# Attention pipeline of an adaLN block: row placing split over two iterations, TensorE products moved one or two steps, head pairs alternating with the batch

## What was changed

VectorE's placing of a batch's rows is cut in two. The ranks and the running count stay at step 10; the other eight small operations (weights, positions, token numbers) move into steps 0 to 2 of the next iteration. All of the routing that stood at steps 6, 7, 8 stands at 7 and 8; the division moves from step 8 to 9 and the first normalisation from 9 to 8. On TensorE, the products with V move from steps 1, 2, 8 and 9 to 2, 4, 9 and 10, the router's logits from 5 to 6, the transposes of the output from 7 to 8, and those of the divided output from 10 to 11. GpSimd sends the rows later in its list, and begins with the low half of the weights. The pair of heads that comes first alternates with the parity of the batch, so that in one step the scores by query (batch i+1) and by key (batch i) mostly use different row groups.

```diff
+        def pair_of(b, half):
+            return (b + half) % PAIRS
 # GpSimd
-                if sending:
-                    send_rows(bz, 0)
+                if s1: ...  # low half of the weights
                 if routing: ...  # residual
-                if s1: ...  # low half of the weights
                 if sending:
-                    send_rows(bz, 1)
+                    send_rows(bz, 0)
...
                 if sending:
-                    send_rows(bz, 2)
+                    send_rows(bz, 1)
                 if routing: ...  # rms
                 if sending:
+                    send_rows(bz, 2)
                     send_rows(bz, 3)
 # ScalarE
                     if closing:
-                        if k == 4:
+                        if k == 5:
                             act.wait_ge(probs_used, HG * 2 * (ba + 1))
 # VectorE
-                        if k == 9:
+                        if k == 8:
                             normed(bn, vecn, pooln, mv0, rstd0, xhat0)
-                    if closing and k == 8:
+                    if closing and k == 9:
                         divide(ba)
                     if placing:
-                        if k in (6, 7, 8):
-                            route(bs, k - 6)
-                        place(bs, k)
+                        if k == 7:
+                            route(bs, 0)
+                            route(bs, 1)
+                        if k == 8:
+                            route(bs, 2)
+                        if k == 10:
+                            place(bs)
+                    if sending and k < 3:
+                        place_rows(i - 4, k)
 # TensorE
-                pair, c, js = BY_QUERY[u]
+                half, c, js = BY_QUERY[u]
+                pair = pair_of(b, half)
...
-                pair, j0 = k // 6, k // 3 % 2 * 2
+                pair, j0 = pair_of(b, k // 6), k // 3 % 2 * 2
...
-                    if closing and k == 1:
+                    if closing and k == 2:
                         values(ba, 1, (0,))
-                    if closing and k == 2:
+                    if closing and k == 4:
                         values(ba, 1, (1, 2, 3))
-                    if placing and k == 5:
+                    if placing and k == 6:
                         ...  # logits
-                    if closing and k == 7:
+                    if closing and k == 8:
                         out_rows(ba)
-                    if s2 and k == 8:
+                    if s2 and k == 9:
                         values(i, 0, (0,))
-                    if s2 and k == 9:
+                    if s2 and k == 10:
                         values(i, 0, (1, 2, 3))
-                    if closing and k == 10:
+                    if closing and k == 11:
                         ...  # transposes of the divided output
```

More of the change, by code:

```diff
@@ L280, in build @@
         pe_rank = steps("pe_rank", "ranks")
-        vec_place = steps("vec_place", "rank filled den w1 at w2 pos_f pos_i tok tok_on")
+        vec_place = steps("vec_place", "rank filled den at w1 pos_f tok w2 pos_i tok_on")
         sent = [sem("sent0"), sem("sent1")]
@@ L408, in place_max @@
             def place_max(b, half):
+                pair = pair_of(b, half)
                 sp.wait_ge(max_turned, 2 * b + half + 1)
                 for c in range(NC):
-                    to = qk_t[2 * SLOT * half + 3 * DK + c:2 * SLOT * half + 2 * SLOT:SLOT, b % 3, 0:HG, :]
+                    to = qk_t[2 * SLOT * pair + 3 * DK + c:2 * SLOT * pair + 2 * SLOT:SLOT, b % 3, 0:HG, :]
                     for n in range(2):
                         at = ROW * c + SLOT * n
-                        sp.dma_start(to[:, :, at:at + SLOT], nmax_t[SLOT * n + 3 * DK + c:P:ROW, b % 2, half]).then_inc(max_in[half][b % 2], 16)
+                        sp.dma_start(to[:, :, at:at + SLOT], nmax_t[SLOT * n + 3 * DK + c:P:ROW, b % 2, pair]).then_inc(max_in[half][b % 2], 16)
             pipeline(iteration)
@@ L472, in send_rows @@
                 s, k = n // K, n % K
-                pool.wait_ge(vec_place.sem, vec_place.after(b, "tok"))
+                pool.wait_ge(vec_place.sem, vec_place.after(b, "pos_i"))
                 pool.wait_ge(act_place.sem, act_place.after(b, "copy"))
@@ L480, in iteration @@
                 bn, b0, b1, bb, bs, bz = i + 3, i + 2, i + 1, i - 2, i - 3, i - 4
-                if sending:
-                    send_rows(bz, 0)
+                if s1:
+                    at = slice(CHUNK * b1, CHUNK * b1 + CHUNK)
+                    pool.wait_ge(act0.sem, act0.after(b1, "w_hi"))
+                    nc.gpsimd.tensor_tensor(we_lo[:, :, at], wstage[:, b1 % 2], we_hi[:, :, at], ALU.subtract).then_inc(low_weights, 1)
                 if routing:
@@ L507, in iteration @@
                     add_turned(b0, 1)
-                if s0:
-                    low_queries(b0, 0)
                 if routing:
@@ L515, in iteration @@
                 if s0:
+                    low_queries(b0, 0)
                     low_keys(b0, 0)
@@ L789, in max_of @@
             def max_of(b, u):
-                pair, c, js = BY_QUERY[u]
-                seg = ROW * (c + 1)
+                half, c, js = BY_QUERY[u]
+                pair, seg = pair_of(b, half), ROW * (c + 1)
                 vec.wait_ge(rows_ready, NQ * b + u + 1)
@@ L803, in turn_max @@
                     vec.wait_ge(max_in[half][b % 2], 16 * 2 * NC * (b // 2))
-                nc.vector.transpose(nmax_t[:, b % 2, half].rearrange("p j w -> p (j w)"), nmax[:, half].rearrange("p j w -> p (j w)")).then_inc(max_turned, 1)
+                pair = pair_of(b, half)
+                nc.vector.transpose(nmax_t[:, b % 2, pair].rearrange("p j w -> p (j w)"), nmax[:, pair].rearrange("p j w -> p (j w)")).then_inc(max_turned, 1)
             def divide(b):
@@ L853, in route, with place, place_rows @@
                     nc.vector.tensor_tensor(gap[:], top[:, :, 1], top[:, :, 0], ALU.subtract).then_inc(vec3c.sem, 1)
-            def place(b, k):
-                to_send = send[:, b % 2]
[L858 to L864, removed]
+            def place(b):
+                vec.wait_ge(pe_rank.sem, pe_rank.after(b, "ranks"))
+                nc.vector.tensor_tensor(rank[:], chain_a[:, 0:NS * E].rearrange("p (s e) -> p s e", e=E),
+                                        filled[:].unsqueeze(1).broadcast_to([P, NS, E]), ALU.add).then_inc(vec_place.sem, 1)
+                vec.wait_ge(vec_place.sem, vec_place.after(b, "rank"))
+                nc.vector.tensor_tensor(filled[:], filled[:], chain_a[:, NS * E:(NS + 1) * E], ALU.add).then_inc(vec_place.sem, 1)
+            def place_rows(b, k):
+                to_send = send[:, b % 2]
+                if k == 0:
                     vec.wait_ge(gap_exp, b + 1)
                     nc.vector.tensor_scalar(den[:], egap[:], 1.0, None, ALU.add).then_inc(vec_place.sem, 1)
-                if k == 11:
-                    vec.wait_ge(vec_place.sem, vec_place.after(b, "den"))
+                    nc.vector.tensor_tensor(at_e[:], chosen[:], rank[:].unsqueeze(2).broadcast_to([P, NS, K, E]), ALU.mult).then_inc(vec_place.sem, 1)
+                if k == 1:
+                    vec.wait_ge(vec_place.sem, vec_place.after(b, "at"))
                     if due(b // 2):
@@ L872, in place @@
                     nc.vector.reciprocal(to_send[:, 0, :, W_WGT], den[:]).then_inc(vec_place.sem, 1)
-                    nc.vector.tensor_tensor(at_e[:], chosen[:], rank[:].unsqueeze(2).broadcast_to([P, NS, K, E]), ALU.mult).then_inc(vec_place.sem, 1)
-                if k == 11:
-                    vec.wait_ge(vec_place.sem, vec_place.after(b, "at"))
+                    nc.vector.tensor_reduce(pos_f[:], at_e[:], AX.X, ALU.add).then_inc(vec_place.sem, 1)
+                    nc.vector.tensor_copy(to_send[:, :, :, W_IDX].bitcast(I32), tok[:]).then_inc(vec_place.sem, 1)
+                if k == 2:
+                    vec.wait_ge(vec_place.sem, vec_place.after(b, "tok"))
                     nc.vector.tensor_tensor(to_send[:, 1, :, W_WGT], to_send[:, 0, :, W_WGT], egap[:], ALU.mult).then_inc(vec_place.sem, 1)
-                    nc.vector.tensor_reduce(pos_f[:], at_e[:], AX.X, ALU.add).then_inc(vec_place.sem, 1)
-                if k == 11:
-                    vec.wait_ge(vec_place.sem, vec_place.after(b, "pos_f"))
                     nc.vector.tensor_copy(pos_i[:, b % 2], pos_f[:]).then_inc(vec_place.sem, 1)
-                    nc.vector.tensor_copy(to_send[:, :, :, W_IDX].bitcast(I32), tok[:]).then_inc(vec_place.sem, 1)
-                if k == 11:
-                    vec.wait_ge(vec_place.sem, vec_place.after(b, "tok"))
                     nc.vector.tensor_scalar(tok[:], tok[:], float(S * K), None, ALU.add).then_inc(vec_place.sem, 1)
@@ L1130, in scores_by_key @@
             def scores_by_key(b, k):
-                pair, j0 = k // 6, k // 3 % 2 * 2
+                pair, j0 = pair_of(b, k // 6), k // 3 % 2 * 2
                 if k % 6 == 0:
```

(11 more changed lines are left out.)

## The program it belongs to

```python
mod = (silu(c) @ wmod).reshape(16, 6, 1, 128); sa, ca, ga, sb, cb, gb = ...
h = layernorm(x) * (1 + ca) + sa                    # x: 16 batches x 256 tokens x 128
Q, K = rope(h @ W_Q.T), rope(h @ W_K.T); V = h @ W_V.T     # 16 heads of 8
attn = softmax(causal(Q @ K.T / sqrt(8)))
x = x + ga * ((attn @ V) @ W_O.T)
h = layernorm(x) * (1 + cb) + sb
xn = rmsnorm(h) * ln_w; logits = xn @ Wg + bg       # 8 experts, top 2 of them
x = x + gb * sum_over_top2(weight * expert(xn))     # 4096 tokens
```

## The kernel as it stood

| | before |
|---|---|
| median of 3 runs | 599.16 us (597.77 to 606.77) |
| profiled execution, its own time | 593.0 us |
| its span | 591.2 us |
| TensorE busy (share of the span) | 487.1 us (82%) |
| VectorE busy | 419.5 us (71%) |
| ScalarE busy | 370.7 us (63%) |
| GpSimd busy | 325.9 us (55%) |
| mean granted clock of TensorE, 100 to 140 us | 1.00 |
| 140 to 180 us | 0.91 |
| 180 to 300 us | 0.83 |
| 300 to 320 us | 1.00 |

### Its profile

How to read it: one execution, slowest core, us unless ns; L and a number is a source line. 1 busy time by engine, 2 the same in 40 slices (tenths; PEclk the granted TensorE clock), 3 DMA queues, 4 the chain that set the end, 5 groups by cost and what they waited for, 6 DMA issues and landing times.

```text
span 591.2 us, 20014 instructions
## 1 busy us (share of the span) xinstructions
PE 487.1 (82%) x6425; PEld 360.9 (61%) x6426; DVE 419.5 (71%) x1378; ACT 370.7 (63%) x916; POOL 325.9 (55%) x469
## 2 busy tenths in 40 slices
PE   4789999999999999999899821599999999999400
PEld 2446666666665666666566521498888888888400
DVE  4564578898867867876788566277777777777466
ACT  2344567777666755766676622388888889898500
POOL 3423235677866766676676777034555455545553
PEclk9999999999977977887799965699999999999955
DMA  8301011121122112202201133312212221121076
GB/s 228 93 28 37 11 48 48 52 61 35 43 65 61 34 39 60 61 11 65 62 28 34 61 88 98 76 39 54 67 51 56 56 53 50 52 55 47 19 237 189
DMA packets 46920, 37.74 MB, mean 64 GB/s; under 512 B 9234, under 2 KB 41573, under 8 KB 46848
## 3 DMA queue, kind: packets, MB, share of 16 engines
q1 hardware_dynamic: 36288, 25.05, 15.5%
q0 software_dynamic: 4544, 8.54, 4.5%
q10 hardware_dynamic: 6016, 3.21, 1.9%
HBM read 24.77 MB, written 12.78 MB: 64 GB/s over the span
## 4 chain that ended last, share of the span: by engine, by line
PE 48%; DVE 23%; issue 9%; ACT 8%; DMA 5%; POOL 3%; SPq 3%; DVEq 1%; ACTq 1%; POOLq 0%
PE bank L1121 5%; PE bank L1162 5%; DVE nmax L797 4%; PE bank L1308 4%; PE bank L1141 4%; PE bank L1310 4%; PE bank L1309 4%; PE bank L1128 4%; PE bank L1329 3%; PE bank L1089 3%; PE bank L1330 2%; ACT qk_t L668 2%; PE bank L1104 2%; PE bank L1331 2%; DVE probs L1023 2%
## 5 line engine op out<-in xcount | busy, mean ns | idle before, releaser
L797 DVE TENSOR_REDUCE nmax<-bank 128x2 f16<-128x384 f32 (+1 forms) x192 | 115.2, 603 | 67.8 <-PE bank L1128 67.5
L609 ACT ACTIVATE probs<-bank 128x512 f32<-128x512 f32 (+1 forms) x192 | 100.6, 525 | 80.2 <-PE bank L1153 74.7
L561 POOL DMA_INDIRECT expert_outs<-probs,number_of x78 | 78.5, 1006 | 94.0 <-ACT probs L697 79.3
L1023 DVE SCALAR_TENSOR_TENSOR probs<-bank,b_sb,probs 128x256 f32<-128x256 f32 x156 | 71.7, 480 | 51.6 <-ACT probs L708 50.9
L1121 PE MATMUL bank<-qk_t 24*64 24x64 f16 (+3 forms) x1024 | 79.2, 260 | 14.1 <-ACT qk_t L668 7.5
L1308 PE MATMUL bank<-xt,we_hi 128*128 128x256 f16 x312 | 85.9, 275 | 3.0 <-DVE probs L1023 1.3
L1309 PE MATMUL bank<-xt,we_hi 128*128 128x256 f16 x312 | 85.8, 275 | 0.0
L1310 PE MATMUL bank<-xt,we_lo 128*128 128x256 f16 x312 | 85.8, 275 | 0.0
L476 POOL DMA_INDIRECT expert_rows<-send,pos_i x64 | 65.7, 1026 | 22.2 <-DVE tok L884 12.3
L688 ACT ACTIVATE hh<-probs 128x256 f16<-128x256 f32 x156 | 64.2, 411 | 20.4 <-DVE probs L1023 18.2
L1141 PE MATMUL bank<-qk_t 32*64 32x256 f16 (+3 forms) x1024 | 75.1, 248 | 2.2 <-DMA qk_t<-nmax_t 2.2
(11 more groups left out here) (157 smaller groups left out, 1079.5 us busy)
## 6 DMA issues: line engine op xcount, KB each, us to landing
g_in<-expert_rows SPq DMA_DIRECT2D x39, 132.0 KB
qk_t<-nmax_t SPq DMA_DIRECT2D x256, 0.5 KB
mod_b<-mod_rows SPq DMA_DIRECT2D x16, 256.0 KB
we_lo<-expert_outs SPq DMA_DIRECT2D x16, 256.0 KB, 3.6
wstage<-in_L_ffn_W1a_dram SPq DMA_DIRECT2D x16, 128.0 KB
wstage<-in_L_ffn_W1b_dram SPq DMA_DIRECT2D x16, 128.0 KB
wstage<-in_L_ffn_W_dram SPq DMA_DIRECT2D x16, 128.0 KB
out_dram<-we_lo ACTq DMA_DIRECT2D x16, 128.0 KB, 3.5
```

The costliest lines, as they stand in the source:

```text
L561: pool.indirect_dma_start(out=outs, out_offset=bass.IndirectOffsetOnAxis(ap=number_of[:, r, s:s + 1], axis=0), in_=y_sb[:, r, s, :], in_of ...
L609: nc.scalar.activation(probs[:, k // 3, first:end], col_bank[k % 2][:, 0:end - first], ACT.Exp, scale=SM_SCALE).then_inc(probs_ready, 1)
L797: nc.vector.tensor_reduce(nmax[:, pair, js[0]:js[-1] + 1, 3 * DK + c], scores, AX.X, ALU.max, negate=True).then_inc(max_ready, 1)
L1023: nc.vector.scalar_tensor_tensor(out=h32[:, f], in0=banks[f][:, TS:2 * TS], scalar=b1_sb[:, 1, bass.ds(e * FB + f, 1)], in1=silu_a[:, f], ...
```

## Timing with the edit

Change in run time: -4.8%.

| | before | after |
|---|---|---|
| median of 10 runs each | 598.93 us (586.24 to 606.77) | 563.4 us (559.25 to 567.04) |
| profiled execution, its span | 591.2 us | 560.6 us |
| TensorE busy | 487.1 us | 447.1 us |
| VectorE busy | 419.5 us | 437.1 us |

The changed kernel is faster: 0.9522 of before, with a 95% interval of 0.9448 to 0.9595. (This ratio and those of the experiments leave out the runs of before that lie more than 1.5% above the fastest one beside them; by the medians it is 563.4 / 598.93 = 0.941.)

What follows compares the result with a forecast made beforehand. TensorE and VectorE were taken to alternate as the limit of the attention pipeline. From 599 us, 13 us for shorter iterations and 12 us for the clock gave 574 us, 8 times in 10 between 556 and 598.

Steps and rivals of the forecast that it cites:

- the 13 us of shorter iterations: Attention pipeline at full clock: about 1 us less in each of some 13 full iterations, 13 us.
- the 12 us of clock: Seven slowed iterations from about 165 us on: clock stays up in part, a bit over half of 20 us, 12 us.
- the crowded end of the iteration: Last two thirds, VectorE busy 0.9 us of each; eight small operations, 1.4 us, move from there into its idle head.
- which may overlap a little at their borders: Scores by query and by key, in different row groups, may overlap a little; no size of its own given.
- a thinner lull: TensorE's thin stretch, busy 0.74 late in each iteration: thinning the lull should keep the clock up in part, 12 us.
- The way to the other side: Lull stays or moves, clock also falls in the six full-clock iterations: costs 17 us, 616 us; over 2% slower 0.09.

## Looking back

### Why the prediction was right on the time and wrong on its terms

The main cause of the outcome is TensorE's clock. In the profiled execution the old kernel's iterations of 17.7 us became 20.6 us from 165 us on, because the granted clock fell to 0.50 for about 7 us in each; the changed kernel ran the same stretch (160 to 300 us) at 1.00 instead of 0.83. With nothing but eight useless matmuls added to each iteration of the old kernel, the clock stayed at 1.00 there, its iterations went back to 17.7 us, and it took 577.99 us, where the old kernel beside it took 583.47 to 606.46 us, median 594.77. The second cause is that scores by query and by key overlap once they lie in different row groups: with the alternating pairs alone an iteration at the full clock fell from 17.7 to 17.3 us, and the kernel took 574.68 us. With both causes set into the old kernel, alternating pairs and useless matmuls, it took 565.49 us; the whole change took 563.4 us.

- The forecast was 574 us, between 556 and 598 us, and faster; the measured time is 563.4 us against 598.93 us. Direction and range held. The gain forecast was 25 us; it is 35.5 us by the medians, about 28 us by the ratio of 0.9522 and 30.6 us between the two profiled spans. That the total came so near is luck in part, as the two terms missed in opposite directions: the 13 us of shorter iterations came to about 13 x 0.3 = 4 us, the 12 us of clock to 20 us and more. The old kernel's ten runs spread from 586.24 to 606.77 us, and only one execution was profiled, so how many iterations slow down in the others is not shown.
- The step "1 us less in each of some 13 full iterations, 13 us" was mis-sized. At the full clock an iteration fell from 17.7 to 17.4 us, 0.3 us. Its reason was wrong as well: eight VectorE operations of the placing, 1.4 us, were said to leave the crowded end of the iteration. The trace of before shows that all but one of them ran after the last maximum of the iteration, and soon after them VectorE waited for TensorE, 1.21 us here and 0.48 us in an iteration at the full clock (VectorE's timeline of before; line 866 is the first of the eight, 804 transposes the last maxima, 872, 873 and 876 are three of the other seven):

```profile
205.92 0.16 DVE L866 TENSOR_SCALAR den<-egap 128x2 f32<-128x2 f32 x1
205.99 0.69 DVE L797 TENSOR_REDUCE nmax<-bank 128x2 f16<-128x512 f32 x1
206.72 0.31 DVE L804 STREAM_TRANSPOSE nmax_t<-nmax 128x128 f16<-128x128 f16 x1
207.15 0.17 DVE L872 RECIPROCAL send<-den 128x2 f32<-128x2 f32 x1
207.23 0.17 DVE L873 TENSOR_TENSOR at_e<-chosen,rank 128x32 f32<-128x32 f32 x1
207.44 0.16 DVE L876 TENSOR_TENSOR send<-send,egap 128x2 f32<-128x2 f32 x1
...
210.24 0.70 DVE L797 TENSOR_REDUCE nmax<-bank 128x4 f16<-128x512 f32 x1 [1.21 <-PE bank L1128]
```

  Only the 0.16 us of line 866 stood ahead of the last maximum. And where the eight went, one of them, a copy of four numbers per partition, now waits under GpSimd's subtraction for the low half of the expert weights: its mean over sixteen rose from 0.17 to 1.02 us (1.28 us from 100 to 260 us), which is 13.6 of the 17.6 us by which VectorE's busy time rose, from 419.5 to 437.1 us with the same number of instructions. Put into a form that does not wait, the copy took 0.15 us, two operations behind it waited instead, and the time was 563.62 us, the same.
- The words "which may overlap a little at their borders" were a term of the sum too small to be given a number. The overlap is enough for all that an iteration gains by itself: the scores of a late step took 0.36 us instead of 0.51 us, and with the pairs alternating alone the iteration was 17.3 us, against 17.4 us with the whole change. The Trainium skill's TensorEngine Tiling (Array Packing), section Tiling Modes, states that different tiles of the array can load weights and multiply in parallel; the interleaved rows of the two score groups agree with it.
- The step on the clock, 12 us for "a bit over half" of seven slowed iterations, named the right cause and was too small. In the profiled executions all seven were given back, 7 x (20.6 - 17.7) = 20 us, and the start of the pipeline gained as well, which the sum left out: TensorE left the half clock by 55 us instead of beyond 61 us, and one iteration there took 14.6 us instead of 22.4 us. An estimate is that some 6 us of it is clock (22.4 against the 16.6 us of the next iteration before); but when the clock rises varies, as a kernel that is the same as the changed one in that part took 17.7 us for this iteration, at 0.50 until 56 us.
- The mechanism given for it, a thinner lull, was put wrongly. By the busy share TensorE's lull became deeper (0.44 and 0.64 us busy in single microseconds, 0.74 and at the lowest 0.65 before), and the clock did not fall. In these two traces the busy share does not tell when the clock falls. Neither part that was tried alone held it: with the products alone the clock fell in two full iterations (578.5 us), with the pairs alone in parts of several (574.68 us); with placing and pairs together it fell in no full iteration from 97 us on (570.1 us). Each of these edits left fewer falls than the seven of the old kernel. Why the pairs help the clock, though they shorten TensorE's busy time, was not settled.
- The way to the other side, a clock that falls in more iterations and costs 17 us, did not come about. In the profiled execution of the changed kernel there was one fall inside the pipeline, near 130 us.

The products' moves brought next to nothing at the full clock: with them alone an iteration took 17.6 us instead of 17.7 us. Without them and with the rest of the change the kernel took 570.1 us instead of 563.4 us, and its profiled execution lost this time at the start and behind the last full iteration, where TensorE stood at half clock earlier, and not in the full iterations (17.2 against 17.4 us). What the split placing is worth by itself is not shown, since it was not tried alone.

### What to carry to other kernels

Look at the granted clock in stretches of one iteration before pricing anything else: here one iteration at a partly halved clock cost 2.9 us more, ten times what the edits gained at a full clock. Useless matmuls in waits that are there anyway can tell whether the clock is the cost: eight of them an iteration took the old kernel's iterations from 20.6 back to 17.7 us. Before moving small operations off a "crowded" engine, check in its timeline whether they stand ahead of or behind the operation that others wait for, and which long GpSimd instruction will run beside their new place. Look for products with few rows that could lie beside others in different row groups: here two groups of scores came to 0.36 us instead of 0.51 us, and their lines interleave in the chain.

### What the runs showed of the hardware that was not expected

A VectorE operation on a few numbers can take as long as the GpSimd instruction beside it: the copy took 1.45 us under a subtraction of 1.67 us, a maximum of two inputs in its place 1.28 us on average, while a reciprocal and two reductions took 0.15 to 0.17 us there. The Trainium skill's GPSIMD Engine Reference, section 1. Specifications, says that GpSimd's SBUF interfaces are shared with VectorE and contended by instructions in a two-port mode or with two SBUF inputs. The 1.28 us of the two-input maximum agree with that; whether the copy ran in a two-port mode no run here shows.

The record of the granted clock can be missing at the start. The profile of before gives 1.00 for 20 to 60 us, yet its matmuls took twice their later time there (eight transposes 0.85 us at 57.40 us, 0.45 us at 79.21 us). In the kernel with nothing but the TensorE products moved the record is there, for the same work at nearly the same speed (348 matmuls each), 20 to 60 us:

```profile
20.00:60.00 40.00, 36.34 (x348) 21.65 (x348) 22.44 (x51) 16.38 (x30) 12.18 (x17) 0.52 0.10 28
```

The Trainium skill's TensorE: Matmul & The Clock Gate, Part 1: The HAM clock gate, section Seeing it yourself, warns that these trace events were seen to be unreliable on trn2; the doubled durations agree with that, and are what to trust.
